# A four-layer graph network on one core: new load order and new instruction order at the start and at the end of the kernel

### What does this kernel compute?

```python
x = _layernorm(x + _L0(x, adj))   # (adj @ (x W + b)) / row sums of adj
x = _layernorm(x + _L1(x, adj))   # relu((adj @ x) kernel) * (row of x is not all zero)
x = _layernorm(x + _L2(x, adj))   # relu(D^-1/2 (adj + I) D^-1/2 x kernel + bias)
x = _layernorm(x + _L3(x, adj))   # attention: alpha = adj * exp(leaky_relu(sj + si + ab)), rows scaled to
                                  # sum 1 = T; H = x Wk0 + T x Wk1 + T T x Wk2 + biases; relu(H)
```

### Which lines change?

The tile x3 of the last group, and its output, are put into X0, the slot's tile of x, which is free by then (`x3(g, last)`). The last group's `norm(2, ...)` no longer waits for a store. In its place `variance_eps(3, g, ...)` of the last group waits until `norm(3, g, ...)` of the group before has read the statistics' tiles that both use. s10 waits for `p2_lo` of all four slots only in the odd slots, and in the even ones for that of its own slot. The last normalisation of slot 3 is done by a new function on DVE, from `power` alone. SP loads xT and adj of a slot ahead of the x of the slot before, and ACT issues the attention loads after `h_hi_part(3, 0)`. The order of all engines is written anew in `first_iteration` and `last_iterations`; `iteration`, the loop's body, keeps its order.

```diff
+        def x3(g, last):
+            return X0[g] if last else X3[g]
...
             for g in range(SLOTS):
-                for load in (load_xT, load_adj, load_x):
+                for load in (load_xT, load_adj):
                     load(g, 0, before=False)
+                if g >= 1:
+                    load_x(g - 1, 0, before=False)
+            load_x(SLOTS - 1, 0, before=False)
...
             def s10(g, k):
                 pe.wait_ge(al_lo_ready, count(g, k))
-                pe.wait_ge(P2_ready, count(SLOTS - 1, k))
+                pe.wait_ge(P2_ready, count(SLOTS - 1 if g % 2 else g, k))
...
             def first_iteration():
                 s1(0, 0, first=True)
+                s1(1, 0, first=True)
                 s2(0, 0, first=True)
-                s1(1, 0, first=True)
+                s2(1, 0, first=True)
                 s1(2, 0, first=True)
                 s1(3, 0, first=True)
-                s2(1, 0, first=True)
                 s2(2, 0, first=True)
                 s2(3, 0, first=True)
-                s1(0, 1, first=True)
                 s3(0, 0, first=True)
+                attention_vectors()
                 s3(1, 0, first=True)
-                attention_vectors()
+                s3(2, 0, first=True)
                 s4(0, 0)
                 s4(1, 0)
...
                 s8a(3, k + 1, last=True)
+                s9(3, k + 1)
                 s8b(3, k + 1, last=True)
-                s9(3, k + 1)
                 s10(0, k + 1)
...
-            def norm(l, g, k):
+            def norm(l, g, k, last=False):
                 act.wait_ge(nmr_ready[l], count(g, k))
-                if l == 2:
+                if l == 2 and not last:
                     act.wait_ge(x3_free[g], 16 * k + 16)
...
+            def load_attention_vectors():
+                for tile, dram in attention_loads:
+                    act.dma_start(tile[:, :], dram).then_inc(aw_loaded, 16)
+                act.dma_start(ab_bc[:, :], ab.to_broadcast([P, 1])).then_inc(aw_loaded, 16)
...
+            def variance_eps(l, g, k, last=False):
+                if last:
+                    dve.wait_ge(x_ready[3][g], k)
                 dve.wait_ge(w0_ready, 1)
                 dve.wait_ge(st_ready[l], count(g, k))
...
+            def norm3(g, k):
+                dve.wait_ge(rstd_ready[3], count(g, k))
+                for t in range(2):
+                    half = X0[g][:, t * F:(t + 1) * F]
+                    last = ts(half, half, nmean[3][g][:, t:t + 1], rstd[3][g][:, t:t + 1], ALU.add, ALU.mult)
+                last.then_inc(x_ready[3][g], 1)
```

More of the change, by code:

```diff
@@ L525, in last_iterations @@
                 s6(2, k + 1)
-                s7(0, k + 1)
+                s7(0, k + 1, last=True)
                 s5(3, k + 1)
@@ L995, in first_iteration @@
                 norm0(2, 0)
[L996 removed]
+                xT_lo_part(0, 1)
                 first_power(3)
                 norm0(3, 0)
[L999 to L1009 removed]
+                xT_lo_part(1, 1)
+                xT_lo_part(2, 1)
+                diag_lo(0, 0)
+                diag_sum(2, 0)
+                xT_lo_part(3, 1)
+                power(1, 0, 0)
+                power(1, 1, 0)
+                masked(0, 0)
+                masked(1, 0)
+                mean_scale(1, 0, 0)
+                mean_scale(1, 1, 0)
+                power(1, 2, 0)
+                first_degree_power(2)
+                first_degree_power(3)
+                masked(2, 0)
                 diag_lo(1, 0)
[L1011 removed]
+                mean_scale(1, 2, 0)
+                diag_lo(2, 0)
                 power(1, 3, 0)
[L1013 to L1015 removed]
                 masked(3, 0)
                 mean_scale(1, 3, 0)
[L1018 removed]
+                diag_sum(3, 0)
+                x_bias(0, 1)
                 diag_lo(3, 0)
@@ L1129, in last_iterations @@
                 mean_scale(1, 0, k + 1)
-                diag_sum(3, k + 1)
+                diag_lo(0, k + 1)
+                diag_sum(2, k + 1)
                 q_lo(0, k)
                 q_lo(1, k)
+                diag_sum(3, k + 1)
                 power(1, 1, k + 1)
@@ L1346, in first_iteration @@
                 first_y0(0)
                 statistics(0, 0, 0)
+                sums0(1, 0)
                 variance_eps(0, 0, 0)
-                sums0(1, 0)
+                first_xT_lo(3)
+                first_x_bias(1)
                 first_y0(1)
+                h_lo_part(2, 0, first=True)
                 statistics(0, 1, 0)
-                sums0(2, 0)
                 variance_eps(0, 1, 0)
                 first_x_bias(2)
+                h_lo_part(3, 0, first=True)
+                sums0(2, 0)
@@ L1355, in first_iteration @@
                 first_y0(2)
                 statistics(0, 2, 0)
+                variance_eps(0, 2, 0)
+                first_x_bias(3)
+                x1_lo(0, 0)
+                x1_lo(1, 0)
                 sums0(3, 0)
-                variance_eps(0, 2, 0)
-                x1_lo(0, 0)
-                w1_lo()
-                x1_lo(1, 0)
-                first_x_bias(3)
                 first_y0(3)
-                from_ring(0, t1_hi_ready, 0, t1_ready)
                 statistics(0, 3, 0)
@@ L1366, in first_iteration @@
                 variance_eps(0, 3, 0)
+                x1_lo(2, 0)
+                w1_lo()
+                from_ring(0, t1_hi_ready, 0, t1_ready)
                 from_ring(1, t1_hi_ready, 0, t1_ready)
-                x1_lo(2, 0)
+                attention_constants()
+                x1_lo(3, 0)
+                from_ring(2, t1_hi_ready, 0, t1_ready)
                 y1(0, 0)
                 statistics(1, 0, 0)
+                y1(1, 0)
+                variance_eps(1, 0, 0)
+                statistics(1, 1, 0)
@@ L1371, in first_iteration @@
+                y1(2, 0)
+                variance_eps(1, 1, 0)
+                statistics(1, 2, 0)
                 mask_of_x1(0, 0)
                 mask_of_x1(1, 0)
-                variance_eps(1, 0, 0)
-                x1_lo(3, 0)
-                y1(1, 0)
-                statistics(1, 1, 0)
-                from_ring(2, t1_hi_ready, 0, t1_ready)
-                attention_constants()
+                variance_eps(1, 2, 0)
                 mask_of_x1(2, 0)
                 mask_of_x1(3, 0)
-                variance_eps(1, 1, 0)
@@ L1382, in first_iteration @@
                 from_ring(3, t1_hi_ready, 0, t1_ready)
-                y1(2, 0)
-                statistics(1, 2, 0)
+                weights_lo()
                 y1(3, 0)
-                variance_eps(1, 2, 0)
                 statistics(1, 3, 0)
@@ L1390, in first_iteration @@
                 xd_lo(1, 0)
-                weights_lo()
                 xd_lo(2, 0)
```

408 lines of the change are left out of this document (191 added, 217 removed).

### What did one profiled run look like?

The page is one execution under the profiler, slowest core; times in us unless marked ns, Lnnn a source line. Parts: engine busy times, 40 slices in busy tenths (PEclk is TensorE's granted clock), DMA queues, the critical chain, the costliest instruction groups (busy, mean ns, idle before and its releaser), DMA issues.

```text
span 559.0 us, 12279 instructions
## 1 busy us (share of the span) xinstructions
PE 536.1 (96%) x4064; PEld 511.6 (92%) x4064; DVE 499.7 (89%) x1221; ACT 418.5 (75%) x929; POOL 459.1 (82%) x575
## 2 busy tenths in 40 slices
PE   6799999999999999999999999999999999999983
PEld 6799999999999999999999999999999998998873
DVE  3999989989999889989899899998899898899676
ACT  4468787687876878687876978768796777875763
POOL 4688898989988899888989899888998898573253
PEclk9899999999999999999999999999999999999998
DMA  8824011340032301422114401324013300201001
GB/s 282 288 65 123 27 39 57 115 169 11 26 121 86 131 19 38 130 102 87 38 35 133 162 9 35 113 88 137 19 38 119 103 24 1 77 2 57 19 1 75
DMA packets 25222, 44.73 MB, mean 80 GB/s; under 512 B 3184, under 2 KB 3824, under 8 KB 25200
## 3 DMA queue, kind: packets, MB, share of 16 engines
q1 hardware_dynamic: 24336, 43.79, 24.3%
q10 hardware_dynamic: 864, 0.66, 0.4%
HBM read 36.05 MB, written 8.39 MB: 79 GB/s over the span
## 4 chain that ended last, share of the span: by engine, by line
PE 82%; DVE 10%; DMA 2%; issue 2%; ACT 2%; SPq 1%; POOL 0%; ACTq 0%; POOLq 0%; DVEq 0%
PE pair L272 37%; PE ring L262 12%; PE ring L264 12%; PE ring L263 12%; PE ring L341 3%; PE pair L262 2%; PE pair L264 2%; PE pair L263 2%; DVE stats L1206 2%; DMA xT_in<-xT_dram 1%; PE ring L365 1%; DVE ring L1286 1%; DVE nod_lo L1244 1%; DMA out_dram<-X 1%; DVE X L1235 1%
## 5 line engine op out<-in xcount | busy, mean ns | idle before, releaser
L645 ACT ACTIVATE X<-X,nmr,rstd 128x256 f32<-128x256 f32 x192 | 104.3, 596 | 51.6 <-POOL nmr L946 49.8
L929 POOL TENSOR_TENSOR rstd<-powin,minus_half 128x2 f32<-128x2 f32 (+1 forms) x124 | 104.1, 842 | 34.9 <-DVE nmean L1212 34.9
L1206 DVE BATCH_NORM_STATS2 stats<-X 128x6 f32<-128x512 f32 x128 | 89.9, 708 | 1.2
L262 PE MATMUL ring<-adj_hi,nod_lo 128*128 128x256 f32 x256 | 73.3, 286 | 1.3 <-DVE nod_lo L1244 1.3
L262 PE MATMUL ring<-W_hi,fea_lo 128*128 128x256 f32 x256 | 72.6, 284 | 1.0 <-DVE fea_lo L1198 1.0
L264 PE MATMUL ring<-adj_hi,nod_hi 128*128 128x256 f32 x256 | 72.3, 282 | 0.0
L263 PE MATMUL ring<-adj_lo,nod_hi 128*128 128x256 f32 x256 | 72.2, 282 | 0.0
L264 PE MATMUL ring<-W_hi,fea_hi 128*128 128x256 f32 x256 | 71.7, 280 | 0.0
L263 PE MATMUL ring<-W_lo,fea_hi 128*128 128x256 f32 x256 | 71.4, 279 | 0.0
L564 ACT ACTIVATE fea_hi<-ring 128x512 fp32r<-128x512 f32 x96 | 56.8, 593 | 18.4 <-PE ring L264 12.4
L1198 DVE TENSOR_TENSOR fea_lo<-ring,fea_hi 128x512 fp32r<-128x512 f32 x96 | 63.8, 683 | 6.5 <-ACT fea_hi L564 6.4
(11 more groups left out here) (123 smaller groups left out, 1910.0 us busy)
## 6 DMA issues: line engine op xcount, KB each, us to landing
adj_in<-adjT_dram SPq DMA_DIRECT2D x64, 256.0 KB, 2.8
xT_in<-xT_dram SPq DMA_DIRECT2D x32, 256.0 KB, 3.3
X<-x_dram SPq DMA_DIRECT2D x32, 256.0 KB, 2.6
out_dram<-X SPq DMA_DIRECT2D x32, 256.0 KB, 2.0
P<-wk_dram SPq DMA_DIRECT2D x3, 256.0 KB, 3.9
P<-w_dram SPq DMA_DIRECT2D x2, 256.0 KB, 5.9
X<-bk_dram SPq DMA_DIRECT2D x3, 128.0 KB, 4.2
P<-w_dram ACTq DMA_DIRECT2D x1, 256.0 KB, 3.8
```

Source lines behind the costliest of these rows:

```text
L262: mm(o, lhs(1, t, i), rhs(0, t), start=t == 0, stop=False)
L645: last = nc.scalar.activation(nodes(X[min(l + 1, 3)][g])[:, t, :], nodes(X[l][g])[:, t, :], ACT.Identity, scale=rstd[l][g][:, t:t + 1], bi ...
L929: tt(rstd[l][g][:, 0:n], powin[l][g][:, 0:n], minus_half[:, 0:n], ALU.pow).then_inc(rstd_ready[l], 1)
L1206: nc.vector.bn_stats(stats[l][g][:, :], by_turns(X[l][g])).then_inc(st_ready[l], 1)
```

### How fast was the old version?

| | |
|---|---|
| median of 3 runs | 560.35 us (559.84 to 560.39) |
| the profiled execution | 560.77 us, its span 559.0 us |
| mean granted clock of TensorE over the span | 0.992 |
| busy share of the span: PE, DVE, POOL, ACT | 96%, 89%, 82%, 75% |
| share of the chain that ended last: PE, DVE | 82%, 10% |

### What did the forecast say?

PE was taken to bound the loop, priced at nothing, with DVE pacing the start from 17.67 us. Start 4.0 plus end 4.1 is 8.1 us off the profiled 560.77: 552.7, median 552.3 us, range 549.3 to 556.6.

### What happened to the run time?

Change in run time: -0.9%.

The changed kernel takes 555.76 us (median of 14 runs, 554.16 to 559.43) where the kernel before, beside it, takes 560.96. The ratio is 0.991, interval 0.990 to 0.993. The forecast of 552.3 us had the sign and the range (549.3 to 556.6) right, but was 3.5 us too low. The profiled execution took 556.83 us, its span 554.9.

The account below looks back on a forecast made before the run.

Parts of the forecast that it names:

- The loop: Six rounds between start and end: PE busy for all 65.45 us of a round, so priced at nothing.
- no first round that loses the start's lead: Against the third rival: POOL's leftover loses the start's lead in the loop's first round, 556.3 us, chance 0.04.
- The end: After the last round: 4.1 us gained, bounds 1.2 and 5.4, from s7(1) and s10(0) coming earlier.
- The last norm: Last normalisation of slot 3, on DVE right behind power: 0.87 us plus 0.1 wake-up, 0.4 us saved.
- the shorter wait of s10: Last group: with s9(3) ahead of s8b(3), s10(0) runs at 533.0, 4.3 us ahead; s10(1) waits about 0.5.
- The start: Before the first s6(0): 4.0 us gained, about midway between bounds of 2.8 and 5.3 us.
- prediction's own path: Start followed step by step in the new order, bringing s6(0) at 47.3 us instead of 52.58: 5.3 us.
- a risk of 1 us from late loads: Start, DVE: if x of slot 0 or b0 is late, first_x_bias(0) delays h_lo0 and s2(0) by 1 us at most.
- The attention step: PE's attention vectors in the start: expected at 24 us, where the kernel before had 30.40.
- the first rival: Attention loads land late, at 28.2 us; the start's gain is lost and the end's stays: 556.3 us, chance 0.10.
- the fourth rival: Attention loads take twice their time or more, PE stands and half clock follows: slower, 562.3 us, chance 0.04.
- the bound from DVE's sum: Start's lower bound from DVE's busy time plus 3 us of waits: s6(0) at 49.8 us, 2.8 us gained.

Follow-up runs that it names:

- e7: Changed kernel with attention loads issued earlier, b0 loaded on SP's queue and h_lo0 ahead of the bias on DVE; 553.07 us, ratio 0.987.
- e1: Changed kernel with the load order and whole first iteration of the kernel before, so the new end alone; 556.76 us, ratio 0.994.
- e10: e7 with the last norm of slot 3 back on ACT; 554.03 us, ratio 0.990.
- e2: Kernel before with only the new load order and new first iteration, so the new start alone; 558.93 us, ratio 0.999.
- e11: Kernel before with twenty-four filler transposes on PE ahead of s2(2, 0); 558.55 us, ratio 0.999.
- e8: Changed kernel with s10 of every slot waiting for p2_lo of all four slots again; 558.94 us, ratio 0.998.
- e5: Changed kernel run again without any edit; 554.57 us, ratio 0.993 to the kernel before.
- e4: Changed kernel with h_lo0 ahead of first_x_bias(0) on DVE; 553.78 us, ratio 0.988.
- e12: e9 with the attention vectors moved behind s3(1) on PE; 553.48 us, ratio 0.990.
- e6: Changed kernel with twelve filler transposes on PE behind s2(3, 0) and twelve behind s3(0, 0); 555.30 us, ratio 0.991.
- e9: e7 with x1 of slot 0 made earlier on ACT and DVE; 554.68 us, ratio 0.992.
- e3: Changed kernel with the attention loads issued ahead of h_hi_part(2, 0) on ACT; 554.69 us, ratio 0.990.

### Why was the prediction right, and where it was not?

**The loop.** Right: 65.45 us a round, and no first round that loses the start's lead (502.3 us from s6(0) to the end in e7, where s6(0) is at 48.69, as in e1, where it is at 54.45).

**The end.** Right in size for the profile it was worked out from, 4.1 us, and in the steps up to s10(0): s7(1), s8b(2) (524.55 for 527.36), s10(0), the three norms that show 0.1 us. That the total agrees is in part luck. The last s11 is 3.2 us earlier than before and not 4.1, mostly since s10(1) waited 1.15 us and not 0.5 (alpha_lo beside POOL); what is behind it is 0.9 us shorter (8.8 us to the end of the span in place of 9.7), where 0.4 was added and taken off again for friction. The last norm gave 0.5 to 0.6 of that (e10), the pair on DVE took 0.74 us, nearer to the 0.87 of the row that was used than to the 0.45 worked out from the page. Over many runs the end gives somewhat less, 3.5 us (e1, interval 2.6 to 4.3): the old end itself takes 504.6 to 506.4 us in three profiles (before, e2, e11), and the profile before was the longest; in e11, the shortest, s7(1) does not wait for the store. What the prediction did not see is how the gain hangs together: it read the shorter wait of s10 as one of several gaps closed, and e8 shows that the new order without it loses 4.5 us, more than the whole 4.1, and 1.7 us of that to the clock.

**The start.** This is the step that failed: the 4.0 us were mis-sized. It measured 0 in the first profile and 2.1 us in e5's; by the ratios, the whole (4.8 us, in e5 4.1) less the end (3.5 us), it is about 1 us, and 0.4 us in e2, each with an interval of about a microsecond on either side. Along the prediction's own path, in the first profile:

- s2(0) "stays at 9.7": it was at 11.52, and s3(0) at 23.86 for 21.8. The prediction had put `first_x_bias(0)` ahead of h_lo0 down as a risk of 1 us from late loads. The loads were there (b0 at 7.0, x at 9.0, just in time); what cost 1.1 us was POOL's adj_lo1, beside which the addition stood. The prediction had seen a row stretched in this way (1.37 us) and took it for friction without looking for what ran beside it. e4 undoes just that: s2(0) is 0.85 us and s6(0) 0.5 to 0.9 us earlier than with the same start in e8 and e5. The rest, 0.77 us before s1(1), came from b0 beside xT1 on another queue (e7).
- The attention step "at 24 us": 27.02. The loads were issued from 17.9 and not from 16.4 us, because s1(3), and h_hi3 behind it, was late, and from the first issue to the last landing they took 9.1 us where 7.9 were expected. This is the first rival, which got 0.10, in a smaller size (it had the last landing at 28.2 us, here it is at 27.0); it happened in this profile, and not in e5's or e8's. It is also the prediction's own sign of being wrong, an attention step after 26 us.
- s4(0) "at 28": 32.84, of which 1.5 us are the half clock behind the two waits. The prediction had a clock of 1.00 as its sign of being right. It saw the fall as a cost only of the fourth rival.
- xd_lo0 "done at 41.4": the first s5 is at 46.66, and it waits 0.96 us, so PE and DVE are late together.

With the first two points mended (e7) s6(0) comes at 48.69, and the forecast's 48.6 is met, which was the middle between the path (47.3) and the bound from DVE's sum (49.8). The order as written did not get there. The path's 47.3 was not reached by any kernel here: in e12, with s3(0) ahead of the path, DVE holds s6(0) at 48.73.

**What brings the fall** is settled in part. Where PE's stands were filled with transposes, the clock stayed at 1.00: in e6, and in e11 at the very place where the kernel before falls. In e9 and e12, with the same loads beside them, moving one step of PE made the difference. So it is the standing still that matters, not the place or the transfers, as far as single traces and the runs' mean clocks show. How long a stand has to be isn't settled. All four unfilled stands of 1.97 us or more brought a fall (before 3.13, e1 3.14, e8 2.50, e9 1.97), and so did the two of 1.66 and 1.48 in the first profile and one of 1.78 in e2; single stands of 1.65 to 1.89 in the same place brought none in e3, e4, e5, e7, e8 and e10, nor did the 1.73 us at the end of the kernel before. In the first profile a fall took 1.5 us from two products; it costs that much only where PE is what the rest waits for, which it was not in the kernel before (e11).
